# Router weights' split and 28 tiles' deviations moved from the expert stage's start into the masked attention's last steps

## The chip, the cores and the metric

One core of a Trainium2 chip runs the whole program. The metric is the device time of one execution in microseconds. The engines run side by side and wait for each other through semaphores: TensorE (PE; its weight loads are PEld), VectorE (DVE), ScalarE (ACT), GpSimd (POOL), and the queue that issues most transfers (SP).

## The reference, cut to what matters

The input is two sequences of 2048 tokens of width 512 in float32. Four blocks follow each other, each with a layer norm in front and a residual sum behind:

```python
x = x + _L0_xattn_ref(_layernorm(x), ctx, ctx, pad, ...)    # attention with rotary positions, 128 keys
x = x + _L0_ffn_ref(_layernorm(x), ...)                     # feed-forward with simulated quantisation
x = x + _L1_xattn_ref(_layernorm(x), ctx, ctx, mask, ...)   # masked attention: 16 heads of 32, 128 keys
x = x + _L1_ffn_ref(_layernorm(x), Wg, bg, We, be)          # experts
...
def _L1_ffn_ref(x, Wg, bg, We, be):
    probs = softmax(x @ Wg + bg)                 # 512 logits for each token
    idx = argmax(probs);  p = probs[idx];  e = idx % 8
    return relu(x @ We[e] + be[e]) * p           # each token goes through one of 8 experts
```

`_layernorm` subtracts the row's mean and divides by the root of the row's variance plus 1e-5.

## The kernel before, in words

The 4096 tokens are 32 tiles of 128 rows, which stay in on-chip memory (`xres`, 512 values a row and four more columns beside them). The stages run one after the other, each a `nc.Block`, and at the end of a block all engines meet at a barrier. Inside a block each engine works through its own list of instructions strictly in order. That order is written out by hand, and semaphores tie the lists together.

Float32 products are taken in three passes over a high and a low part: `hi = round(w)`, `lo = w - hi`, and `hi*hi + hi*lo + lo*hi`. ACT makes the high part (a copy into the type fp32r), DVE or POOL the low part (a subtraction).

**The masked attention** (`masked_attention_stage`, L1513) goes through the tiles in pairs, with the work of a tile spread over three steps. For a tile, PE makes the scores, DVE masks them and takes maxima, ACT takes exponentials (L1717), DVE inverts their sums (`invert`, L1820), POOL scales the probabilities in two halves (`scale`, L1675), PE turns them (L1970), ACT copies what was turned (`turned_probs`, L1711), and PE weighs the values (L1986). ACT and DVE split the result (`attn_high`, L1724; `attn_low`, L1830), PE projects it (L1909 to L1911), DVE adds it to the residual (`add_out`, L1826) and takes the row's sums for the next layer norm (`row_stats`, L1836). The last pair of tiles, 30 and 31, has two more steps behind it, in which the pipeline runs empty. At the stage's start SP loads what the router will need: the weights `wg`, the bias and some tables (`RouterAhead`, L246).

**The expert stage** (`expert_stage`, L2031) starts behind the barrier at L1640. It takes the 32 tiles one by one through the router, then 39 tiles of sorted tokens through the experts. For a router tile ACT normalises (`norm`, L2230) with the tile's deviation and shift, which stand in the columns beside the row. PE turns it (`turn`, L2481), ACT takes the high part (`take_hi`, L2237), DVE the low part (`take_lo`, L2309), and PE makes the logits: one product for the bias (L2492) and twelve with the weights' parts (L2495 to L2497). PE turns tile t+1 ahead of the logits of tile t. Behind the logits DVE finds the best expert, ACT takes the exponentials and rounds a piece of the expert weights (`weights_high`, L2252), and POOL makes their low parts.

At the start of that stage, before the change:

- SP issues the eight experts' weights (L2125), 1 MB each.
- ACT makes the high part `wg_hi` of the router weights (L2255), then normalises tiles 0 and 1.
- DVE aggregates the sums of tiles 0 to 3 into mean and variance (`deviations`, L2278 to L2282), prepares constants (L2285 to L2301: ones, a triangle, the split bias), makes the low part `wg_lo` (L2303), takes tile 0's low part (L2309), and then aggregates the 28 other tiles.
- POOL makes the deviations with a power (L2165), then a product, a copy and a negation (L2167 to L2170), for tiles 0 to 3 first and for the other 28 later.
- PE turns tiles 0 and 1 and makes the logits of tile 0 once the constants, the low part of the weights and the low part of x are there.

The lines that set this order:

```python
act.wait_ge(rstd_ready, 1 if t < TPC else 2)      # norm: ACT waits for POOL's deviations
deviations(slice(0, TPC))                         # DVE, first in the stage; TPC is 4
dve.wait_ge(wg_hi_ready, 1)                       # DVE, behind the constants
nc.vector.tensor_tensor(wg_lo[:], wg[:], wg_hi[:], ALU.subtract).then_inc(wg_lo_ready, 1)
take_lo(0)
deviations(slice(TPC, TILES))
```

Of the kernel before, what the change touches and what calls it, by code (L numbers as in the profile page):

```python
# [4 lines left out]
F32 = mybir.dt.float32  # L5
# [9 lines left out]
P = 128  # L15
# [230 lines left out]
class RouterAhead:  # L246
# [3 lines left out]
    def __init__(self, nc, whole):  # L250
# [6 lines left out]
        self.tables = nc.alloc_sbuf_tensor_at("router_tables", [P, TABLES_WIDTH], F32, offset=at[2])  # L257
        self.loaded = whole.enter_context(nc.semaphore("ld_router"))

# [5 lines left out]
def rope_attention_stage(nc, io, xres, front_offset, ident, seen, ahead):  # L265
# [8 lines left out]
    with ExitStack() as stage:  # L274
# [38 lines left out]
        ld_turning, ld_wo, act_warm = sem("ld_turning"), sem("ld_wo"), sem("act_warm")  # L313
# [114 lines left out]
        with ExitStack() as early:  # L428
# [11 lines left out]
            with nc.Block() as block:  # L440
# [39 lines left out]
                def _(act):  # L480
                    act.wait_ge(half_ready, 1)
                    nc.scalar.activation(row_scale[:, 0:1], minus_half[:, 0:1], ACT.Identity).then_inc(act_warm, 1)
# [1030 lines left out]
def masked_attention_stage(nc, io, xres, ident, seen, masked, router):  # L1513
# [5 lines left out]
    with ExitStack() as stage:  # L1519
# [118 lines left out]
        assert next_offset(nc) <= router.offset  # L1638

        with nc.Block() as block:  # L1640
# [15 lines left out]
            def _(pool):  # L1656
                nc.gpsimd.memset(minus_half[:], -0.5).then_inc(half_ready, 1)
# [26 lines left out]

                def body(n, j, b, b_before, b_next):
                    for t, s in enumerate(plan(n)):
# [7 lines left out]
                        if s["N"]:  # L1694
                            add_bias(tile + 2 * NT + 1)

# [3 lines left out]
            def _(act):  # L1700
# [45 lines left out]
                def body(n, j, b, b_before, b_next):  # L1746
                    for t, s in enumerate(plan(n)):
# [30 lines left out]
            def _(dve):  # L1778
# [58 lines left out]

                nc.vector.memset(tiny[:], 1e-9).then_inc(set_up, 1)
# [192 lines left out]
def expert_stage(nc, io, xres, front_offset, ident, seen, ahead):  # L2031
# [9 lines left out]
    with ExitStack() as stage:  # L2041
# [8 lines left out]

        we_offset = next_offset(nc)
        we = sb("we", [P, EXPERTS, KB, D])
        wg_hi_offset = next_offset(nc)
        wg_hi = sb("wg_hi", [P, KB, D], F32R)
        be = sb("be", [P, EXPERTS, D])
# [49 lines left out]
        wg_hi_ready, wg_lo_ready, constants = sem("wg_hi_ready"), sem("wg_lo_ready"), sem("constants")  # L2105
# [15 lines left out]
        with nc.Block() as block:  # L2121
# [35 lines left out]
            def _(pool):  # L2157
# [30 lines left out]
                def scatter_rows(g):  # L2188
                    pool.wait_ge(slots_ready, g + 1)
                    pool.wait_ge(rstd_ready, 2)  # L2190
# [28 lines left out]
            def _(act):  # L2219
                def norm(t):  # L2220
                    if t >= 2:
                        act.wait_ge(turned, t - 1)
                    if t < GATES:
                        act.wait_ge(rstd_ready, 1 if t < TPC else 2)
# [29 lines left out]
                act.wait_ge(ahead.loaded, 48)  # L2254
                nc.scalar.copy(wg_hi[:], wg[:]).then_inc(wg_hi_ready, 1)  # L2255
# [393 lines left out]
```

## Time and profile before

| what | value |
|---|---|
| median of three runs | 1575.21 us (1571.79 to 1577.0) |
| profiled execution, its own time | 1575.25 us |
| span of that execution, first to last instruction | 1573.4 us |
| busy: PE, DVE, ACT, POOL | 94%, 75%, 56%, 31% of the span |
| mean granted TensorE clock | 0.978 |
| PE, ACT, POOL in the masked attention's part, 917 to 1303.58 us | 358.83, 310.27, 180.24 us busy |
| PE, ACT, POOL in the expert stage, 1303.58 to 1573.4 us | 245.65, 132.40, 127.99 us busy |

Times of the trace count from the first instruction of the span. Busy shares are means over stages with different limits. What a change in one place is worth is read from that place: which engine waits there, for whom, and what else would have ended at about the same time. A granted clock of 1.00 is TensorE's full speed (2.4 GHz), 0.50 half of it.

### The profile page before, as it was taken

To read this page: it belongs to the slowest core of one execution; us is meant where nothing else is said; L and a number is where in the kernel's file an instruction comes from. 1 tells how busy PE (TensorE), PEld (TensorE's weight loads), DVE (VectorE), ACT (ScalarE), POOL (GpSimd) and SP (SyncE) were. 2 spreads that over 40 slices of the span, in tenths; PEclk is the share of its full clock that TensorE was granted. 3 is DMA by queue.
4 is the path that set the end of the run, shared out by engine and by line. 5 is a ranking of instruction groups with operands and counts; after the bars stand their busy time and mean duration, and the time that the engine had idled before them with its cause. 6 is when DMAs were issued, how large, how long until landed. Compare 5 with 4: busy or idle time off the path is not lost. (4 is left out here: it accounts for less than half of the span.)

```text
span 1573.4 us, 30700 instructions
## 1 busy us (share of the span) xinstructions
PE 1476.6 (94%) x10998; PEld 1084.1 (69%) x11022; DVE 1183.0 (75%) x2306; ACT 881.8 (56%) x2092; POOL 489.3 (31%) x436
## 2 busy tenths in 40 slices
PE   7899999999999999699998997999999978998997
PEld 5677777777777776444443466888888866776885
DVE  5677778886777665488878857888888756787775
ACT  3444444444444444456568727888888865664342
POOL 0122222222222221200003544545555424664333
PEclk9999999999999999799999998999999998999998
DMA  8411111110111101113306610000000006226541
GB/s 303 155 45 43 43 43 43 44 39 15 35 34 42 36 8 75 44 83 138 147 1 254 248 38 3 4 2 3 3 4 3 4 1 267 82 82 194 190 150 59
DMA packets 47808, 118.35 MB, mean 75 GB/s; under 512 B 9422, under 2 KB 15950, under 8 KB 46032
## 3 DMA queue, kind: packets, MB, share of 16 engines
q1 hardware_dynamic: 42016, 100.03, 18.0%
q0 software_dynamic: 5680, 16.85, 2.7%
q8 instruction: 68, 1.11, 0.3%
q14 instruction: 44, 0.36, 0.1%
HBM read 78.89 MB, written 39.80 MB: 75 GB/s over the span
## 5 line engine op out<-in xcount | busy, mean ns | idle before, releaser
L1717 ACT ACTIVATE c_probs<-c_score,c_minus_top 128x128 f32<-128x128 f32 x512 | 183.7, 423 | 1.5 <-DVE c_minus_top L1814 1.5
L1675 POOL TENSOR_TENSOR c_probs<-c_probs,c_recip 128x1024 f32<-128x1024 f32 x64 | 121.5, 1899 | 175.7 <-DVE c_recip L1820 175.7
L689 POOL TENSOR_TENSOR a_attn_lo_parts<-a_attn,a_attn_hi_parts 128x512 fp32r<-128x512 f32 x64 | 80.3, 1288 | 250.1 <-ACT a_attn_hi_parts L747 250.1
L1717 ACT ACTIVATION_READ_ACCUMULATOR c_probs<-c_score,c_minus_top 128x1 f32 x512 | 134.0, 262 | 0.0
L743 ACT COPY a_attn<-a_pv_ps 128x512 f32<-128x512 f32 x64 | 37.0, 578 | 162.6 <-PE a_pv_ps L998 162.5
L425 PE MATMUL a_bank<-a_x_hi_parts,a_wq_hi 128*128 128x256 f32 x512 | 106.6, 290 | 0.3 <-PEq L440 0.3
L2237 ACT CAST d_xT_hi<-d_turn 128x512 fp32r<-128x512 f32 x71 | 41.7, 587 | 112.0 <-PE d_turn L2481 112.0
L425 PE MATMUL a_bank<-a_x_lo_parts,a_wq_hi 128*128 128x256 f32 x512 | 102.8, 282 | 0.0
L425 PE MATMUL a_bank<-a_x_hi_parts,a_wq_lo 128*128 128x256 f32 x512 | 102.5, 282 | 0.0
L966 PE MATMUL a_bank<-a_wo_hi,a_attn_hi_parts 128*128 128x512 f32 x256 | 102.4, 400 | 0.0
L967 PE MATMUL a_bank<-a_wo_lo,a_attn_hi_parts 128*128 128x512 f32 x256 | 101.1, 395 | 0.0
L968 PE MATMUL a_bank<-a_wo_hi,a_attn_lo_parts 128*128 128x512 f32 x256 | 100.5, 393 | 0.0
L712 ACT ACTIVATE a_q<-a_bank,a_shift,a_gain 128x256 f32<-128x256 f32 x60 | 30.4, 556 | 120.6 <-PE a_bank L417 120.6
L1315 PE MATMUL b_gate<-b_xT,ahead_gateT 128*128 128x512 bf16 x338 | 89.6, 383 | 4.6 <-ACT b_xT L1193 3.9
L1217 ACT ACTIVATE b_silu<-b_gate,ahead_scale 128x512 f32<-128x512 f32 x88 | 60.2, 684 | 59.4 <-PE b_gate L1315 59.4
L1273 DVE SCALAR_TENSOR_TENSOR b_hidden<-b_up,ahead_scale,b_silu 128x512 f32<-128x512 f32 x88 | 65.7, 747 | 35.3 <-PE b_up L1315 35.2
L1315 PE MATMUL b_up<-b_xT,ahead_upT 128*128 128x512 bf16 x349 | 90.7, 382 | 0.2
L685 POOL TENSOR_TENSOR a_x_lo_parts<-a_q,a_x_hi_parts 128x512 fp32r<-128x512 f32 x30 | 40.6, 1373 | 155.3 <-ACT a_x_hi_parts L718 155.3
L425 PEld LDWEIGHTS a_bank<-a_x_hi_parts,a_wq_hi 128*128 128x128 f32 x512 | 78.8, 189 | 13.7 <-issue 7.9
L1970 PE MATMUL c_bank<-ident,c_probs 128*128 128x128 f32 x512 | 70.0, 281 | 17.3 <-POOL c_probs L1675 17.0
L1811 DVE COPY_PREDICATED_SCALAR c_score<-c_masks,c_tiny 128x1024 f32 x64 | 82.2, 1284 | 4.7 <-issue 4.6
L727 ACT ACTIVATE a_probs<-a_score_ps 128x1024 f32<-128x1024 f32 x64 | 65.8, 1028 | 34.1 <-PE a_score_ps L983 34.1
(309 smaller groups left out, 4295.3 us busy)
## 6 DMA issues: line engine op xcount, KB each, us to landing
hidden<-b_hidden SPq DMA_DIRECT2D x5, 2816.0 KB, 8.1
b_hidden<-hidden SPq DMA_DIRECT2D x5, 2816.0 KB, 10.9
xres<-in_x SPq DMA_DIRECT2D x8, 1024.0 KB, 14.4
d_we<-in_we SPq DMA_DIRECT2D x8, 1024.0 KB, 12.9
xres<-in_w_gate_up SPq DMA_DIRECT2D x7, 1024.0 KB, 5.5
d_got<-rows SPq DMA_DIRECT2D x20, 258.0 KB, 2.9
xres<-rows SPq DMA_DIRECT2D x19, 258.0 KB, 2.8
a_rot<-in_rot SPq DMA_DIRECT2D x16, 256.0 KB, 3.1
```

The source lines that it names most:

```text
L425: last = nc.tensor.matmul(out[:, i, :], w[:, k, cols], x[:, k, :], start=(j == 0 and i == 0), stop=(j == len(products) - 1 and i == 1))
L689: nc.gpsimd.tensor_tensor(of_spread(attn_lo, g), of_spread(attn, g), of_spread(attn_hi, g), ALU.subtract).then_inc(attn_lo_ready, 1)
L727: nc.scalar.activation(buf, score_ps[:, p % 2], ACT.Tanh, scale=1.0 / (DH0 ** 0.5 * GROK)).then_inc(capped, 1)
L966: nc.tensor.matmul(out, hi, w_hi, start=first, stop=False)
L967: nc.tensor.matmul(out, hi, w_lo, start=False, stop=False)
L968: return nc.tensor.matmul(out, lo, w_hi, start=False, stop=last)
L1273: nc.vector.scalar_tensor_tensor(hidden[:, n % KEPT, i, :], up_ps[:, u % RING, :], up_scale[:, i:i + 1], silu[:, u % RING, :], ALU.mult, A ...
L1315: last = nc.tensor.matmul(ps[:, u % RING, :], w[:, k, i * P:(i + 1) * P], xT[:, n % 2, k, :], start=(k == 0), stop=(k == KB - 1))
L1675: nc.gpsimd.tensor_tensor(part, part, recip[:, t % 2, heads].unsqueeze(2).to_broadcast([P, HALF, KEYS]), ALU.mult).then_inc(scaled, 1)
L1717: last = nc.scalar.activation(probs[:, t, at, :], score_ps[:, h, g, :], ACT.Exp, bias=minus_top[:, h, g:g + 1], accum_out=total[:, t, at:a ...
L1811: ch.step(nc.vector.copy_predicated(part, masks[:, j, t, :].unsqueeze(1).to_broadcast(shape), tiny[:].unsqueeze(2).to_broadcast(shape)))
L1970: last = nc.tensor.transpose(out[:, g * P:(g + 1) * P], probs[:, t % 2, QUADS * h + g, :], ident[:])
```

## The change

Three things move from the start of the expert stage to the last steps of the masked attention, all behind tile 31's own step (`tile == TILES - 1`) and ahead of the two steps in which the pipeline runs empty. ACT makes `wg_hi` behind tile 31's exponentials and first turned probabilities. DVE aggregates the 28 tiles that are complete by then (0 to 27, `EARLY`) and then makes `wg_lo`. POOL makes the deviations, shifts and token columns of these 28 tiles behind tile 31's last scaling. In the expert stage, only tiles 28 to 31 (`LATE`) are left to aggregate, behind the first low part, and the waits for the moved pieces go. `wg_hi` gets a fixed place in memory that the masked attention no longer reads by then, and small buffers (`router_early`) are set aside below the router's. POOL fills one more constant at the masked attention's start, and one semaphore that nothing waited for is dropped.

```diff
@@ masked_attention_stage, gpsimd
+                def early_deviations():
+                    ch = Chain(pool, router.pool_step)
+                    pool.wait_ge(router.loaded, 48)
+                    pool.wait_ge(router.var_ready, 1)
+                    rstd = xres[:, EARLY, COL_RSTD]
+                    ch.step(nc.gpsimd.tensor_tensor(rstd, rstd, router.minus_half[:, EARLY], ALU.pow))
+                    ch.wait()
+                    ch.step(nc.gpsimd.tensor_tensor(router.shifted[:, EARLY], xres[:, EARLY, COL_MEAN], rstd, ALU.mult))
+                    ch.wait()
+                    nc.gpsimd.tensor_copy(xres[:, EARLY, COL_TOKEN], router.table("token")[:, EARLY])
+                    nc.gpsimd.tensor_scalar(xres[:, EARLY, COL_SHIFT], router.shifted[:, EARLY], -1.0, None, ALU.mult)
...
+                        if isinstance(tile, int) and tile == TILES - 1:
+                            early_deviations()
@@ masked_attention_stage, scalar
                         if "PT0" in s:
                             for h in (0, 1):
                                 turned_probs(here(f"PT{h}").full, here(f"PT{h}").out, h)
+                        if isinstance(tile, int) and tile == TILES - 1:
+
+                            act.wait_ge(router.loaded, 48)
+                            nc.scalar.copy(router.wg_hi[:], router.wg[:]).then_inc(router.wg_hi_ready, 1)
@@ masked_attention_stage, vector
+                def early_moments(o):
+
+                    dve.wait_ge(freed["dve"], o.emptied[1])
+                    for t in range(router.EARLY):
+                        ch.step(nc.vector.bn_aggr(router.mv[:, t, :], seen.stats[:, t, :]))
+                    ch.wait()
+                    ch.step(nc.vector.tensor_copy(xres[:, EARLY, COL_MEAN], router.mv[:, EARLY, 0]))
+                    ch.wait()
+                    nc.vector.tensor_scalar(xres[:, EARLY, COL_RSTD], router.mv[:, EARLY, 1], LN_EPS, None, ALU.add).then_inc(router.var_ready, 1)
...
+                        if isinstance(tile, int) and tile == TILES - 1:
+                            early_moments(use(n, j, t, "O"))
+                            dve.wait_ge(router.wg_hi_ready, 1)
+                            nc.vector.tensor_tensor(router.wg_lo[:], router.wg[:], router.wg_hi[:], ALU.subtract)
@@ expert_stage, gpsimd
                 pool.wait_ge(var_ready, 1)
-                deviations(slice(0, TPC))
-                pool.wait_ge(var_ready, 2)
-                deviations(slice(TPC, TILES))
+                deviations(LATE)
@@ expert_stage, scalar
                     if t < GATES:
-                        act.wait_ge(rstd_ready, 1 if t < TPC else 2)
+                        if t >= LATE.start:
+                            act.wait_ge(rstd_ready, 1)
...
-                act.wait_ge(ahead.loaded, 48)
-                nc.scalar.copy(wg_hi[:], wg[:]).then_inc(wg_hi_ready, 1)
                 norm(0)
@@ expert_stage, vector
-                deviations(slice(0, TPC))
                 nc.vector.memset(ones[:], 1.0).then_inc(constants, 1)
...
-                dve.wait_ge(wg_hi_ready, 1)
-                nc.vector.tensor_tensor(wg_lo[:], wg[:], wg_hi[:], ALU.subtract).then_inc(wg_lo_ready, 1)
...
                 take_lo(0)
-                deviations(slice(TPC, TILES))
+                deviations(LATE)
@@ expert_stage, tensor
                     if t == 0:
                         pe.wait_ge(constants, CONSTANTS)
-                        pe.wait_ge(wg_lo_ready, 1)
```

The first place is DVE's list at the end of the masked attention, from tile 31's last inversion of sums (`c_recip`) to the barrier's branch; `c_bank` holds projected rows, `seen_stats` the row sums. Before:

```order
L1820 RECIPROCAL c_recip<-c_total 128x8
L1826 TENSOR_TENSOR xres<-c_bank,xres 128x512
L1830 TENSOR_TENSOR c_attn_lo_parts<-c_bank,c_attn_hi_parts 128x512
L1836 BN_STATS seen_stats<-xres 128x6
L1826 TENSOR_TENSOR xres<-c_bank,xres 128x512
L1836 BN_STATS seen_stats<-xres 128x6
L1640 UNCONDITIONAL_BRANCH
```

The same place of DVE's list in the changed kernel, whose line numbers are higher:

```order
L1850 RECIPROCAL c_recip<-c_total 128x8
L1872 BN_AGGR router_early<-seen_stats 128x2 x28
L1874 COPY xres<-router_early 128x28
L1876 TENSOR_SCALAR xres<-router_early 128x28
L1933 TENSOR_TENSOR router_wg_lo<-router_wg,router_wg_hi 128x2048
L1856 TENSOR_TENSOR xres<-c_bank,xres 128x512
L1860 TENSOR_TENSOR c_attn_lo_parts<-c_bank,c_attn_hi_parts 128x512
L1866 BN_STATS seen_stats<-xres 128x6
L1856 TENSOR_TENSOR xres<-c_bank,xres 128x512
L1866 BN_STATS seen_stats<-xres 128x6
L1651 UNCONDITIONAL_BRANCH
```

28 aggregations, a copy, an addition and the weights' low part now stand ahead of tile 30's residual addition.

The second place is DVE's list in the expert stage, from the last constant (`d_origin`) to tile 1's low part (the second `d_xT_lo`). Before:

```order
L2301 MEMSET d_origin 1x1
L2303 TENSOR_TENSOR router_wg_lo<-router_wg,d_wg_hi 128x2048
L2309 TENSOR_TENSOR d_xT_lo<-d_turn,d_xT_hi 128x512
L2278 BN_AGGR d_early<-seen_stats 128x2 x28
L2280 COPY xres<-d_early 128x28
L2282 TENSOR_SCALAR xres<-d_early 128x28
L2309 TENSOR_TENSOR d_xT_lo<-d_turn,d_xT_hi 128x512
```

The same stretch of DVE's list in the changed kernel:

```order
L2344 MEMSET d_origin 1x1
L2350 TENSOR_TENSOR d_xT_lo<-d_turn,d_xT_hi 128x512
L2322 BN_AGGR d_early<-seen_stats 128x2 x4
L2324 COPY xres<-d_early 128x4
L2326 TENSOR_SCALAR xres<-d_early 128x4
L2350 TENSOR_TENSOR d_xT_lo<-d_turn,d_xT_hi 128x512
```

The first low part of x follows the constants directly, and four tiles' moments are left behind it where 28 stood; the four that stood ahead of the constants are gone.

The third place is ACT's list across the barrier: `c_probsT` are turned probabilities, `d_xn` the normalised rows. Before:

```order
L1717 ACTIVATE c_probs,c_total<-c_score,c_minus_top 128x128 x4
L1711 COPY c_probsT<-c_bank 128x512 x4
L1724 CAST c_attn_hi_parts<-c_bank 128x512
L1640 UNCONDITIONAL_BRANCH
L2218 UNCONDITIONAL_BRANCH
L2255 CAST d_wg_hi<-router_wg 128x2048
L2230 ACTIVATE d_xn<-xres 128x512 x2
L2237 CAST d_xT_hi<-d_turn 128x512 x2
```

ACT's list across the same barrier in the changed kernel:

```order
L1743 ACTIVATE c_probs,c_total<-c_score,c_minus_top 128x128 x4
L1737 COPY c_probsT<-c_bank 128x512 x2
L1803 CAST router_wg_hi<-router_wg 128x2048
L1737 COPY c_probsT<-c_bank 128x512 x2
L1750 CAST c_attn_hi_parts<-c_bank 128x512
L1651 UNCONDITIONAL_BRANCH
L2263 UNCONDITIONAL_BRANCH
L2276 ACTIVATE d_xn<-xres 128x512 x2
L2283 CAST d_xT_hi<-d_turn 128x512 x2
```

The router weights' high part has moved from the head of the expert stage to a place between the second and the third of tile 31's four turned pieces.

## Rows read from the trace of the kernel before

**Rows 1.** Windows view: stretch, its length, busy us (instructions) by engine, clock, DMA.

```profile
1284.63:1289.85 5.22, 1.09 (x8) 0.86 (x9) 1.49 (x3) 3.92 (x18) 3.78 (x2) 0.89 0.00 0
1301.87:1308.09 6.22, 0.00 (x1) 0.00 (x1) 5.50 (x20) 2.77 (x3) 2.61 (x6) 0.81 0.51 146
1310.61:1316.18 5.57, 5.57 (x13) 4.32 (x14) 2.77 (x31) 0.78 (x2) 3.22 (x1) 0.51 1.04 402
1316.54:1319.62 3.08, 3.08 (x17) 2.48 (x15) 1.96 (x5) 2.80 (x6) 2.25 (x5) 1.00 1.05 410
```

**Rows 2.** Chain of waits across the barrier: start us, us, engine, tile, line.

```profile
1303.63 0.39 DVE d_early L2278 x4
...
1307.22 0.82 ACT d_xn L2230
...
1308.09 1.13 PE d_turn L2481 x4
...
1309.24 0.59 ACT d_xT_hi L2237
...
1309.86 0.70 DVE d_xT_lo L2309
...
1310.61 0.79 PE d_out L2492
```

**Rows 3.** Timeline of DVE, 1287 to 1313: start, us, line, op; idle before.

```profile
1287.62 0.20 DVE L1820 RECIPROCAL c_recip<-c_total 128x8 f32<-128x8 f32 x1
1296.40 0.69 DVE L1826 TENSOR_TENSOR xres<-c_bank,xres 128x512 f32<-128x512 f32 x1 [8.57 <-PE c_bank L1911]
1298.05 0.69 DVE L1830 TENSOR_TENSOR c_attn_lo_parts<-c_bank,c_attn_hi_parts 128x512 fp32r<-128x512 f32 x1 [0.96 <-ACT c_attn_hi_parts L1724]
...
1304.38 0.17 DVE L2285 MEMSET d_ones<- 128x128 bf16 x1
...
1307.13 0.06 DVE L2301 MEMSET d_origin<- 1x1 f32 x1
1307.22 2.29 DVE L2303 TENSOR_TENSOR router_wg_lo<-router_wg,d_wg_hi 128x2048 fp32r<-128x2048 f32 x1
...
1310.47 1.95 DVE L2278 BATCH_NORM_AGGREGATE d_early<-seen_stats 128x2 f32<-128x6 f32 x28
...
1312.68 0.19 DVE L2282 TENSOR_SCALAR xres<-d_early 128x28 f32<-128x28 f32 x1
```

**Rows 4.** Timeline of ACT, 1287 to 1307 us.

```profile
1287.36 1.19 ACT L1711 COPY c_probsT<-c_bank 128x512 f32<-128x512 f32 x2
1291.00 0.59 ACT L1711 COPY c_probsT<-c_bank 128x512 f32<-128x512 f32 x1 [2.45 <-PE c_bank L1970]
...
1303.60 1.90 ACT L2255 CAST d_wg_hi<-router_wg 128x2048 fp32r<-128x2048 f32 x1 [5.58 <-PEq L1640]
```

**Rows 5.** Timeline of POOL, 1287 to 1319 us.

```profile
1287.90 1.90 POOL L1675 TENSOR_TENSOR c_probs<-c_probs,c_recip 128x1024 f32<-128x1024 f32 x1 [1.39 <-DVE c_recip L1820]
...
1312.96 4.87 POOL L2165 TENSOR_TENSOR xres<-xres,d_early 128x28 f32<-128x28 f32 x1 [5.77 <-DVE xres L2282]
...
1318.37 0.32 POOL L2170 TENSOR_SCALAR xres<-d_early 128x28 f32<-128x28 f32 x1
```

**Rows 6.** Timeline of POOL and DVE at 633 us, in the rotary attention.

```profile
633.55 5.10 POOL L704 TENSOR_TENSOR ahead_rstd<-ahead_rstd,a_minus_half 128x30 f32<-128x30 f32 x1 [0.99 <-DVE ahead_rstd L165]
...
633.69 0.19 DVE L169 TENSOR_TENSOR seen_top<-seen_top,seen_low 128x30 f32<-128x30 f32 x1
```

**Rows 7.** POOL's bias additions and scalings: min/median/max ns, first and last start.

```profile
L1669 POOL TENSOR_TENSOR xres<-xres,masked_bo x32: 1267/1285/3437, 932.1 to 1237.4; 128x512 f32<-128x512 f32 x24, 128x512 f32 x8
...
L1675 POOL TENSOR_TENSOR c_probs<-c_probs,c_recip x64: 1896/1899/1902, 949.7 to 1287.9; 128x1024 f32<-128x1024 f32 x64
```

**Rows 8.** Landing of the first two weight transfers (L2125, from 1303.6 and 1304.0 us).

```profile
DMA to landing us min/median/max: 5.9/6.9/8.0
```

**Rows 9.** Timeline of PE: tile 31's second turned half.

```profile
1289.85 1.97 PE L1970 MATMUL c_bank<-ident,c_probs 128*128 128x128 f32 x8 [2.19 <-POOL c_probs L1675]
```

More of the change, by code:

```diff
@@ L246, with __init__ @@
 class RouterAhead:
-    def __init__(self, nc, whole):
+    EARLY = TILES - TPC
+    def __init__(self, nc, whole, wg_hi_offset):
         widths = [-(-width // 8) * 8 for width in (KB * D, ROW, TABLES_WIDTH)]
@@ L257, in __init__ @@
         self.tables = nc.alloc_sbuf_tensor_at("router_tables", [P, TABLES_WIDTH], F32, offset=at[2])
+        self.wg_hi_offset = wg_hi_offset
+        self.wg_hi = nc.alloc_sbuf_tensor_at("router_wg_hi", [P, KB, D], F32R, offset=wg_hi_offset)
+        self.below = self.offset - 16 * TILES
+        early = nc.alloc_sbuf_tensor_at("router_early", [P, 4 * TILES], F32, offset=self.below)
+        self.mv = early[:, 0:2 * TILES].rearrange("p (t c) -> p t c", c=2)
+        self.minus_half, self.shifted = early[:, 2 * TILES:3 * TILES], early[:, 3 * TILES:4 * TILES]
         self.loaded = whole.enter_context(nc.semaphore("ld_router"))
+        self.wg_hi_ready, self.var_ready, self.pool_step = (whole.enter_context(nc.semaphore("router_" + x)) for x in ("wg_hi", "var", "pool_step"))
     def table(self, name, parts=P):
@@ L312, in rope_attention_stage @@
         ld_small, ld_ctx, ld_wk, ld_wv = sem("ld_small"), sem("ld_ctx"), [sem("ld_wk0"), sem("ld_wk1")], sem("ld_wv")
-        ld_turning, ld_wo, act_warm = sem("ld_turning"), sem("ld_wo"), sem("act_warm")
+        ld_turning, ld_wo = sem("ld_turning"), sem("ld_wo")
         ld_wq, ld_x0, ld_x = sem("ld_wq"), sem("ld_x0"), sem("ld_x")
@@ L481, in _ @@
                     act.wait_ge(half_ready, 1)
-                    nc.scalar.activation(row_scale[:, 0:1], minus_half[:, 0:1], ACT.Identity).then_inc(act_warm, 1)
+                    nc.scalar.activation(row_scale[:, 0:1], minus_half[:, 0:1], ACT.Identity)
                     act.wait_ge(ld_turning, 48)
@@ L1637, in masked_attention_stage @@
         HALF = H1 // 2
-        assert next_offset(nc) <= router.offset
+        assert next_offset(nc) <= router.below
+        EARLY = slice(0, router.EARLY)
         with nc.Block() as block:
@@ L1656, in _ @@
             def _(pool):
+                nc.gpsimd.memset(router.minus_half, -0.5)
                 nc.gpsimd.memset(minus_half[:], -0.5).then_inc(half_ready, 1)
@@ L2049, in sem @@
             return stage.enter_context(nc.semaphore("d_" + name))
+        be = sb("be", [P, EXPERTS, D])
+        wg_hi_offset = next_offset(nc)
+        assert wg_hi_offset == ahead.wg_hi_offset
+        sb("wg_hi", [P, KB, D], F32R)
+        wg_hi = ahead.wg_hi
         we_offset = next_offset(nc)
         we = sb("we", [P, EXPERTS, KB, D])
-        wg_hi_offset = next_offset(nc)
-        wg_hi = sb("wg_hi", [P, KB, D], F32R)
-        be = sb("be", [P, EXPERTS, D])
         xn = sb("xn", [P, 2, D])
@@ L2104, in expert_stage @@
         ld_we, ld_be = [sem("ld_we0"), sem("ld_we1")], sem("ld_be")
-        wg_hi_ready, wg_lo_ready, constants = sem("wg_hi_ready"), sem("wg_lo_ready"), sem("constants")
+        constants = sem("constants")
+        LATE = slice(ahead.EARLY, TILES)
         var_ready, rstd_ready, pool_step, dve_step = sem("var_ready"), sem("rstd_ready"), sem("pool_step"), sem("dve_step")
@@ L2189, in scatter_rows @@
                     pool.wait_ge(slots_ready, g + 1)
-                    pool.wait_ge(rstd_ready, 2)
+                    pool.wait_ge(rstd_ready, 1)
                     if g >= 1:
@@ L2376, in each @@
                         return x.unsqueeze(1).to_broadcast([1, n, EXPERTS])
-                    dve.wait_ge(rstd_ready, 2)
+                    dve.wait_ge(rstd_ready, 1)
                     ch.wait()
@@ L2563, in build_program @@
         ahead = Ahead(nc, whole)
-        router = RouterAhead(nc, whole)
+        router = RouterAhead(nc, whole, next_offset(nc) + 4 * EXPERTS * D)
         masked = MaskedAhead(nc, whole, front_offset, MASKED_OFFSET)
```

## The prediction

> **What bounds the kernel now.** I read the page first: the span is 1573.4 us inside a profiled execution of 1575.25 us, so 1.85 us lie around it, and the median of the three timed runs (1575.21 us) is the same time within 0.04 us. I work against the profiled execution. TensorE is nearly always at work, so a change on other engines pays only where TensorE stands idle for them. The stretches come next: before the expert stage TensorE has no work from 1301.87 to 1308.09 us, 6.22 us long [rows 1]. That is the place of the change.
>
> The chain of waits says what fills that gap [rows 2]. The barrier releases the engines at 1303.6. DVE takes four tiles' moments, POOL makes deviations of them, and only then ACT normalises tile 0, at 1307.22. PE turns it at 1308.09, ACT copies the high part from 1309.24 to 1309.83, DVE takes the low part from 1309.86, and the first router matmul starts at 1310.61. From there on the chain is the stage's own work to the end of the kernel, and none of it waits for a fixed moment except the expert weights' transfers (below). So the question is: how much earlier does the matmul of 1310.61 start, and does anything ahead of the barrier get later?
>
> The third view is the timeline of DVE, ACT and POOL around the masked attention's end. It shows the holes: DVE is free from 1287.82 (1287.62 + 0.20) to 1296.40 [rows 3], ACT from 1288.55 (1287.36 + 1.19) to 1291.00 [rows 4], POOL from 1289.80 (1287.90 + 1.90) to the barrier [rows 5].
>
> **The change part by part.**
>
> *Work put into the holes.* DVE, from 1287.82: 28 aggregations, a copy and an add, which took from 1310.47 to 1312.87 (1312.68 + 0.19), that is 2.40 us, where they stood before [rows 3]; they end at 1290.22. ACT, from 1288.55: the high part of the router weights, 1.90 us [rows 4], to 1290.45. Behind it stand the last turned probabilities, which PE hands over at 1291.00, so 0.55 us are to spare. DVE, from 1290.45: the low part, 2.29 us [rows 3], to 1292.8. Behind it stand tile 30's residual addition, due at 1296.40, and the later low parts of the attention: 3.6 us to spare. POOL, from about 1290.3: the power, product, copy and negation for 28 tiles, 5.73 us where they stood (1312.96 to 1318.37 + 0.32) [rows 5], to about 1296.0, with the barrier 7 us away. PE's instructions are the same. I put all of this at 0. If the cover on ACT were gone altogether, PE's next product would come 1.90 − 0.55 = 1.35 us late.
>
> *Two engines on one memory port.* What the trace does not show is the 28-tile power beside the 2.29 us subtraction. From one side: under the 5.10 us power of 30 tiles in an earlier stage, a subtraction of DVE with two SBUF operands, begun 0.14 us later, took 0.19 us, so nothing held it [rows 6]. From the other: POOL's bias additions take 1.29 us in the median, but one took 3.44 [rows 7], 2.15 us more. That is a price for a POOL operation that stands beside a long DVE one, and POOL has 7 us for it. I take 0, as the first row is the same operation.
>
> The Trainium skill (SBUF — State Buffer, section "Who interferes with whom") says that a VectorE instruction with two SBUF inputs and a GpSimd instruction that reads SBUF exclude each other, and that the second waits for the whole of the first. The 3.44 us row agrees [rows 7], the 0.19 us row does not [rows 6]. By that rule the subtraction would wait for the power (1290.3 + 4.87), end at about 1297.5, and push the addition of 1296.40 to 1298.1; the next operation is due at 1298.05 [rows 3], so the sum below would be 0.1 us smaller.
>
> *What goes from the start of the expert stage.* ACT's 1.90 us copy goes and tile 0's deviation is there already, so ACT normalises tile 0 at 1303.60 instead of 1307.22, and the high part ends 2.61 us later (1307.22 to 1309.83) [rows 2], at 1306.21. On DVE the four aggregations with copy and add go, and the constants start at 1303.63 instead of 1304.38. They last to 1307.19 (1307.13 + 0.06), that is 2.81 us [rows 3], so now they end at 1306.44. The 2.29 us low part behind them is gone as well. The first low part of x therefore starts at about 1306.47, where it stood at 1309.86: **3.39 us earlier**. What is late next is no longer POOL but DVE's constants, by 0.23 us over ACT. The other removals (24 fewer aggregations behind the first low part, 4.87 us of power on POOL) lie beside the first logits, which fill PE from 1310.61 to 1316.18 [rows 1], and I cost them at nothing.
>
> *The clock of the first logits.* The first tile of logits takes 5.57 us at a granted clock of 0.51, that is the 1.2 GHz level; the next takes 3.08 at 1.00 [rows 1]. So the clock costs 2.49 us there. After the change PE turns tile 0 at 1304.47 (1303.60 + 0.87, as 1308.09 stands behind 1307.22), so it idles 2.6 us, turns two tiles, idles again and starts the logits at 1307.22 (1306.47 + 0.75, as 1310.61 behind 1309.86): 5.35 us behind 1301.87. The nearest row is the stretch from 1284.63 to 1289.85: 5.22 us with only 1.09 us of transposes (x8) in it, and the granted clock fell within it (mean 0.89) [rows 1]. The new gap is about as long and holds eight transposes too, so I take the same fall and the same 5.57 us. The bounds: 2.49 us gained if the clock holds, 2.49 us lost if the second tile's logits run at 1.2 GHz as well.
>
> *The weights behind it.* ACT rounds the first expert's weights only behind the first logits, which would end at 1316.18 − 3.39 = 1312.8. The two transfers that it waits for were issued by 1304.0 and land 8.0 us later at most [rows 8], by 1312.0. They stay covered, by 0.8 us and by what ACT does in between.
>
> **Sum:** 0 + 0 − 3.39 + 0 = −3.39 us, so 1575.25 − 3.39 = **1571.8 us**.
>
> **The rivals.**
>
> *The clock holds.* The logits start at 1307.2 and take 3.08 us: 1575.25 − 3.39 − 2.49 = 1569.4. For it: the gap of 6.22 us with nothing in it [rows 1] is cut into one of 2.6 us and a shorter one. Against it: the stretch with 1.09 us of work in 5.22 us, in which the clock fell although its second gap was 2.19 us [rows 9] and so its first 1.94 (5.22 − 1.09 − 2.19). The Trainium skill (TensorE: Matmul & The Clock Gate, section "HAM oscillation — how this bites in real kernels") puts the fall down to idle gaps beyond a certain length; the gaps that are left here are shorter than that, so by that rule the clock holds. The stretch just named, whose gaps were shorter still, does not agree.
>
> *Part is given back.* The first logits start earlier but stay at 1.2 GHz for longer, through the second tile (up to 2.49 us), or ACT's copy is in the way of the last turned probabilities (up to 1.35 us). At the far end: 1575.25 − 3.39 + 2.49 = 1574.3. For it: the 0.55 us of slack on ACT is the thinnest of all. Against it: PE's own order does not change, and ACT's copy took 1.90 us with all the others at work.
>
> *POOL's last scaling starves (slower).* The scaling of tile 31's second half starts at 1287.90, and PE's next transposes wait for it. From 1287.82 DVE now works without a break until 1292.8. If that kept POOL from its operands, the scaling would end 4.95 us later, and the kernel would come to 1575.25 − 3.39 + 4.95 = 1576.8; it is slower from 3.39 us of delay on. For it: the bias addition of 3.44 us. Against it: all 64 scalings took 1.896 to 1.902 us [rows 7], whatever DVE did beside them, and the aggregations have one operand.
>
> *The change does not do what it says.* Tile 0 is ready early, but the first matmul stays where it was because something else in the gap ends last: 1575.2. For it: only that the end of this gap hangs on DVE's chain of constants, which I move as one piece. Against it: those constants wait for nothing but each other and a load issued at the masked attention's start, and ran without a gap before.
>
> **How the numbers follow.** Forecast (1570.5 to 1573) 0.60; clock holds 0.15; part given back 0.14; starved scaling 0.05; no effect 0.06. The three runs of before span 1571.79 to 1577.0, so the median of a few runs moves by a microsecond or two by itself. 0.3% (4.73 us) is about what a measurement of this kernel can tell from no change: faster means under 1570.5, slower over 1579.9. The clock rival is faster by that measure in four cases of five (0.12); the forecast lies 1.3 us short of it and gets there by scatter in about one of four (0.15): 0.27. Slower needs the starved scaling and scatter on top: 0.03. The rest is 0.70. The range takes in the clock's two bounds, 1569.4 and 1574.3, with some scatter: 1568.6 to 1574.9. It leaves out the starved scaling and the edge of no effect.
>
> **What would show it.** Right: PE's idle stretch ahead of the stage's first logits shrinks by about 3.4 us, with eight transposes inside; the first low part of x starts about 2.8 us behind the barrier, directly behind the constants; the wait of ACT for POOL's deviation is gone; the barrier stands where it stood; the last scaling takes 1.90 us; the first logits take 5.57 us. Wrong: logits at 3.08 us (clock); turned probabilities of tile 31 that start behind ACT's copy and not behind PE; a longer last scaling; tile 30's addition that starts behind DVE's low part; or an equal gap ended by another engine.

## The result

The changed kernel takes 1572.88 us (median of 20 runs, 1568.42 to 1576.07), the kernel before, timed in the same rounds, 1575.82 us (median of 20, 1571.79 to 1579.37). The ratio is 0.9982 with a 95% interval of 0.9973 to 0.999: 2.9 us faster, under the 0.3% that count as a difference here. The forecast was 1571.8 us with no difference as the likeliest outcome, from −3.39 us.

| what | before | after |
|---|---|---|
| profiled execution, its own time | 1575.25 us | 1568.42 us |
| span of that execution | 1573.4 us | 1566.6 us |
| mean granted TensorE clock | 0.978 | 0.981 |
| barrier (POOL's first instruction behind it) to first router matmul | 7.02 us | 3.69 us |
| last scaling's start to barrier | 15.68 us | 14.43 us |
| first tile of logits | 5.57 us | 4.84 us |

The chain of waits of the changed kernel across the barrier (start us, us, engine, tile, line), which answers to [rows 2]:

```profile
1302.08 0.10 issue
1302.18 0.17 DVE d_ones L2328
...
1304.46 0.42 DVE d_bg_parts L2343
1304.89 0.05 issue
1304.94 0.06 DVE d_origin L2344
1304.99 0.03 issue
1305.03 0.70 DVE d_xT_lo L2350
1305.73 0.04 issue
1305.77 0.79 PE d_out L2532
```

Where POOL, ACT, PE and ACT again stood, there is now one engine: DVE goes through its constants from the barrier to 1305.00 and takes the low part at once. ACT and PE run beside it, as the timeline of these two shows (start, us, engine, line, operation; in brackets the idle time before and what ended it):

```profile
1302.10 1.52 ACT L2276 ACTIVATE d_xn<-xres 128x512 f32<-128x512 f32 x2 [5.59 <-PEq L1651]
1302.97 1.97 PE L2522 MATMUL d_turn<-ident,d_xn 128*128 128x128 f32 x8 [2.61 <-ACT d_xn L2276]
1304.12 0.59 ACT L2283 CAST d_xT_hi<-d_turn 128x512 fp32r<-128x512 f32 x1 [0.50 <-PE d_turn L2522]
...
1305.77 0.79 PE L2532 MATMUL d_out<-d_bg_parts,d_ones_r 128*128 128x512 f32 x1 [0.83 <-DVE d_xT_lo L2350]
```

ACT no longer waits for POOL: it normalises tile 0 at the barrier and has the high part at 1304.71, 0.29 us ahead of DVE. What was moved ahead of the barrier stands in the holes. The same timeline around tile 31's last turned probabilities, which answers to [rows 3 to 5]:

```profile
1287.49 1.91 DVE L1872 BATCH_NORM_AGGREGATE router_early<-seen_stats 128x2 f32<-128x6 f32 x28
1287.65 1.90 POOL L1687 TENSOR_TENSOR c_probs<-c_probs,c_recip 128x1024 f32<-128x1024 f32 x1 [1.38 <-DVE c_recip L1850]
1288.05 2.05 ACT L1803 CAST router_wg_hi<-router_wg 128x2048 fp32r<-128x2048 f32 x1
...
1290.00 4.86 POOL L1702 TENSOR_TENSOR xres<-xres,router_early 128x28 f32<-128x28 f32 x1 [0.45 <-DVE xres L1876]
1290.13 2.29 DVE L1933 TENSOR_TENSOR router_wg_lo<-router_wg,router_wg_hi 128x2048 fp32r<-128x2048 f32 x1 [0.28 <-ACT router_wg_hi L1803]
1290.76 0.59 ACT L1737 COPY c_probsT<-c_bank 128x512 f32<-128x512 f32 x1 [0.65 <-PE c_bank L2014]
...
1294.88 0.69 DVE L1856 TENSOR_TENSOR xres<-c_bank,xres 128x512 f32<-128x512 f32 x1 [2.46 <-PE c_bank L1955]
```

ACT's copy ends at 1290.10 and the next turned probabilities still wait 0.65 us for PE. DVE's low part ends at 1292.42, and tile 30's addition still waits 2.46 us for PE. The last scaling takes its 1.90 us.

The windows of the changed kernel (stretch, its length, busy us and instructions of PE, its weight loads, DVE, ACT and POOL, granted clock, DMA) from the last scaling to the barrier, on to the first router matmul, and through the first tile of logits; the last one answers to the third of [rows 1]:

```profile
1287.65:1302.08 14.43, 9.32 (x64) 7.24 (x64) 7.80 (x35) 4.21 (x6) 7.54 (x5) 0.88 0.00 1
1302.08:1305.77 3.69, 1.97 (x8) 1.57 (x8) 3.31 (x14) 2.90 (x5) 0.16 (x2) 0.59 0.72 185
1305.77:1310.61 4.84, 4.84 (x13) 3.80 (x14) 1.17 (x7) 0.50 (x1) 1.64 (x4) 0.61 1.02 386
```

And windows of the kernel before: from the last scaling to the barrier, a stretch among the expert products, and everything behind the first logits; the last line is the changed kernel's window behind its first logits:

```profile
1287.90:1303.58 15.68, 10.58 (x64) 8.14 (x64) 3.37 (x5) 2.41 (x5) 1.90 (x1) 0.78 0.00 1
1455.80:1459.30 3.50, 3.50 (x11) 2.69 (x10) 2.62 (x5) 0.00 (x0) 1.37 (x3) 0.52 0.53 159
1316.18:1573.40 257.22, 238.10 (x1206) 192.62 (x1204) 194.58 (x468) 127.10 (x233) 122.16 (x154) 0.98 0.41 141
1310.61:1566.60 255.99, 236.82 (x1206) 191.37 (x1204) 194.63 (x468) 127.01 (x233) 119.60 (x150) 0.98 0.43 148
```

The spans of the two profiled executions differ by 6.8 us, twice the forecast. From the barrier to the first matmul it is 3.33 us. Before the barrier the same 64 matmul instructions take 1.25 us less, at a clock of 0.88 instead of 0.78, and the first logits take 0.73 us less, at 0.61 instead of 0.51. Of the rest, 0.25 us lie ahead of the last scaling (1287.90 and 1287.65) and 1.23 behind the first logits, where PE is busy 1.28 us less on the same 1206 instructions. The second window of before, 3.50 us at a clock of 0.52, is a stretch that loses such an amount, and the same products of the changed kernel show none like it. The question for the experiments is which of these belong to the change and which to the clock of one execution.

### The profile page after: what moved, and what is told of

It reads as the page before. It is cut to its first block and busy times, and to the rows that moved or that the text cites. A ratio compares the mean times of both kernels' runs of the same rounds, so it can differ in the third digit from the quotient of the medians.

```text
span 1566.6 us, 30676 instructions
## 1 busy us (share of the span) xinstructions
PE 1473.1 (94%) x10998; PEld 1081.3 (69%) x11022; DVE 1183.8 (76%) x2306; ACT 880.9 (56%) x2092; POOL 488.0 (31%) x437
## 6 DMA issues: line engine op xcount, KB each, us to landing
xres<-in_x SPq DMA_DIRECT2D x8, 1024.0 KB, 14.3
```

## The experiments

Each version was timed in turn with the kernel before on one chip; that kernel's median was 1573.8, 1573.5 and 1575.9 us in the three groups, so ratios are compared and not times across groups. Diffs are against the changed kernel and show only the lines that matter.

**Deviations moved, the weights' split back at the expert stage's start.**

```diff
@@ expert_stage, scalar
+                act.wait_ge(ahead.loaded, 48)
+                nc.scalar.copy(wg_hi[:], wg[:]).then_inc(wg_hi_ready, 1)
                 norm(0)
@@ expert_stage, vector, behind the constants
+                dve.wait_ge(wg_hi_ready, 1)
+                nc.vector.tensor_tensor(wg_lo[:], wg[:], wg_hi[:], ALU.subtract).then_inc(constants, 1)
```

> Only the 28 tiles' deviations are moved; the router weights' high and low part stand at the start of the expert stage again. Measured in the trace from the barrier's release to the first router matmul: 7.03 us in the kernel before (1303.58 to 1310.61), 3.69 in the changed one (1302.08 to 1305.77). My theory: this stretch is the longer of two chains, ACT's (what stands ahead of the first normalisation, then 2.61 us) and DVE's (what stands ahead of the first low part), so the two halves of the change do not add. Here ACT copies 1.90 us first and ends its high part at about 4.4; DVE has 2.8 us of constants and then 2.29 us of low weights, to 5.2. So the first router matmul stands at 5.9 to 6.0 us, 1.1 us earlier than before, where the whole change gives 3.34. Rival (the halves add, and POOL's chain was the whole wait): with POOL's chain gone the stretch is 3.7 to 4.0 us. Time: 1.1 us under before by my theory, about 3 by the rival.

Measured: ratio 0.9999 (0.9988 to 1.0009), and the timeline behind its barrier at 1312.11:

```profile
1312.12 1.90 ACT L2295 CAST router_wg_hi<-router_wg 128x2048 fp32r<-128x2048 f32 x1 [5.56 <-PEq L1651]
1313.93 1.52 ACT L2270 ACTIVATE d_xn<-xres 128x512 f32<-128x512 f32 x2
...
1315.05 2.29 DVE L2342 TENSOR_TENSOR router_wg_lo<-router_wg,router_wg_hi 128x2048 fp32r<-128x2048 f32 x1
...
1317.26 0.68 DVE L2348 TENSOR_TENSOR d_xT_lo<-d_turn,d_xT_hi 128x512 fp32r<-128x512 f32 x1
...
1318.00 0.79 PE L2530 MATMUL d_out<-d_bg_parts,d_ones_r 128*128 128x512 f32 x1 [1.23 <-DVE d_xT_lo L2348]
```

From the barrier to the first matmul 5.89 us. POOL is out of the chain, but the low part of the weights stands behind DVE's constants and ends last. In the profile this half is worth 7.02 − 5.89 = 1.13 us. The interval of the ratio has room for that and for nothing, but not for the 3 us of the rival.

**The split moved, the deviations back.** Here POOL's power for tiles 0 to 3 and DVE's four aggregations stand behind the barrier again, and those of tiles 4 to 31 behind the first low part, as before.

```diff
@@ expert_stage, vector
+                deviations(slice(0, TPC))
                 nc.vector.memset(ones[:], 1.0).then_inc(constants, 1)
...
                 take_lo(0)
-                deviations(LATE)
+                deviations(slice(TPC, TILES))
```

> Only the router weights' split is moved; all deviations are made in the expert stage as before. My theory: ACT's first normalisation still waits for POOL's deviation of the first four tiles, so the stretch from the barrier to the first router matmul stays at 7.0 us and the time is that of before within noise; this half alone is worth nothing, and together with the other it is worth 2.2 us more than the other alone. Rival (4.2 us of weights' work taken off two engines pays by itself): the stretch falls to about 4.7 us (7.03 less the 2.29 of the low part) and the time by about 2 us.

Measured: ratio 0.9993 (0.9984 to 1.0002), barrier at 1304.36:

```profile
1308.08 1.52 ACT L2274 ACTIVATE d_xn<-xres 128x512 f32<-128x512 f32 x2 [9.28 <-POOL xres L2214]
...
1310.71 0.69 DVE L2349 TENSOR_TENSOR d_xT_lo<-d_turn,d_xT_hi 128x512 fp32r<-128x512 f32 x1 [2.66 <-ACT d_xT_hi L2281]
...
1311.46 0.79 PE L2531 MATMUL d_out<-d_bg_parts,d_ones_r 128*128 128x512 f32 x1 [0.55 <-DVE d_xT_lo L2349]
```

7.10 us, nothing gained: ACT waits for POOL's deviation, and DVE waits 2.66 us for ACT. The interval of the ratio has room for the rival's 2 us; the chain does not. So in the profiles the two halves are worth 1.13 and −0.08 us alone and 3.33 us together. Each shortens one of two chains that end at the same low part.

**Four constants behind the first low part.** If DVE's constants are what ends last now, fewer of them ahead give back what ACT's chain leaves, about 0.25 us. Four of the eight (`ones`, `carry`, `base`, `origin`) are not needed for the first logits.

```diff
@@ expert_stage, vector
-                nc.vector.memset(ones[:], 1.0).then_inc(constants, 1)
-                nc.vector.memset(carry[:], 0.0).then_inc(constants, 1)
...
                 take_lo(0)
+                nc.vector.memset(ones[:], 1.0).then_inc(constants, 1)
+                nc.vector.memset(carry[:], 0.0).then_inc(constants, 1)
+                nc.vector.tensor_copy(base[:], ahead.table("base")).then_inc(constants, 1)
+                nc.vector.memset(origin[:, EXPERTS:], float(NO_ROW)).then_inc(constants, 1)
@@ expert_stage, tensor
-                        pe.wait_ge(constants, CONSTANTS)
+                        pe.wait_ge(constants, 4)
```

> The changed kernel, with four of DVE's eight constants (two fills, one cast, one single value, none of them read by the first logits) moved behind the first low part of x. My theory: in the changed kernel DVE's constants are what ends last, some 0.25 us behind ACT's high part; here the stretch from the barrier to the first router matmul falls from 3.69 to about 3.45 us, and the first low part waits for ACT instead of following a constant. Rival (ACT's chain is late already): it stays at 3.69. The time can't show 0.25 us.

Measured: barrier 1303.35, first matmul 1306.70, so 3.35 us, 0.34 less. The low part did not wait for ACT as expected: it started at 1305.95, 0.03 us behind the last constant ahead of it, because the transposes took 1.36 us here instead of 1.97 and ACT was early. In a second profile (below), with transposes of 1.97 us, ACT's high part ended last, at 1310.57 against 1310.50 for the constants, and the stretch was 3.41 us.

But the ratio was 0.9969 (0.9959 to 0.9979), a gain beside the changed kernel that 0.34 us don't explain. Once more, beside the changed kernel itself (at the end), it was 0.9985 (0.9974 to 0.9995), no better than that. The first figure went with the clock: the mean granted clock of its eight runs was 0.980 to 0.982, that of the twelve later ones 0.975 to 0.979. The reading of a single group would have misled here.

**ACT's copy made twice**, to use up the cover that the prediction called the thinnest.

```diff
@@ masked_attention_stage, scalar
                             nc.scalar.copy(router.wg_hi[:], router.wg[:]).then_inc(router.wg_hi_ready, 1)
+                            act.wait_ge(router.wg_hi_ready, 1)
+                            nc.scalar.copy(router.wg_hi[:], router.wg[:]).then_inc(router.wg_hi_ready, 1)
@@ masked_attention_stage, vector
-                            dve.wait_ge(router.wg_hi_ready, 1)
+                            dve.wait_ge(router.wg_hi_ready, 2)
```

> The changed kernel, with ACT's high part of the router weights made twice in a row in the hole of the masked attention. Theory of the prediction: the hole has 0.55 us to spare, so about 1.3 us of the second copy (1.90) come through to PE: the barrier stands about 1.3 us later behind the start of tile 31's last scaling (14.43 us in the changed kernel, 1287.65 to 1302.08, of which up to 1.5 us hang on PE's clock). Rival: the turned probabilities that stand behind the copy are needed only by the product that follows PE's output projection of tile 30, which PE is still busy with for more than 2 us, so the cover is longer than the hole: ACT's copies start 1.3 us later and nothing else moves, barrier at the same distance at the same clock.

Measured: 1573.36 us in a single run, and the timeline (last scaling at 1292.80):

```profile
1295.28 1.90 ACT L1805 CAST router_wg_hi<-router_wg 128x2048 fp32r<-128x2048 f32 x1
...
1297.08 1.07 ACT L1737 COPY c_probsT<-c_bank 128x512 f32<-128x512 f32 x2
...
1299.04 0.39 PE L1955 MATMUL c_bank<-c_wo_hi,c_attn_hi_parts 128*128 128x512 f32 x1
...
1299.84 1.08 PE L2032 MATMUL c_bank<-c_probsT,c_vals 128*32 128x128 f32 x32
```

The turned probabilities now do start late, directly behind ACT's second copy, and nothing comes of it: the last scaling to the barrier takes 14.34 us (14.43 with one copy). PE has tile 30's output product to do first, and only `1299.84` needs them, 1.69 us after they are there (1297.08 + 1.07). ACT's real cover was over 3 us, not 0.55: the second copy used 1.90 us of it, and 1.69 us were left on PE's side. On DVE, whose low part now ran from 1297.21 to 1299.50, 0.45 us were left until tile 30's addition (1299.95) and 0.97 us of waiting behind that addition.

**Matmuls that fill PE's gaps.** The other open point was the clock. Three versions add matmuls whose results nobody reads: 3 at the expert stage's start and 4 behind the first transposes; 6 and 7 ahead of the turned halves of tile 31; and all of these together, with 5 more at the masked attention's end and the four constants behind.

```diff
@@ expert_stage, tensor (first version)
+                def fill(n):
+                    for _ in range(n):
+                        nc.tensor.matmul(out_ps[:, RING - 1, :], wg_hi[:, 0, 0:P], wg_hi[:, 0, :], start=True, stop=True)
+
+                fill(3)
                 turn(0)
...
                         turn(t + 1)
+                    if t == 0:
+                        fill(4)
@@ masked_attention_stage, tensor (second version)
                         if "PT2" in s:
+                            if isinstance(tile, int) and tile == TILES:
+                                fill(begin(here("PT2")), 7)
...
                         if "PT0" in s:
+                            if isinstance(tile, int) and tile == TILES - 1:
+                                fill(begin(here("PT0")), 6)
```

> The changed kernel, with seven matmuls added at the start of the expert stage whose result is written over later: three ahead of tile 0's transposes and four between tile 1's transposes and the first logits. They fill the wait in which the granted clock falls. Theory (the clock that the first logits find is set by the pauses ahead of them): the first logits, which took 4.84 us in the changed kernel's profile and 5.57 in the one before, take 3.1 to 3.3 us, the stretch from the barrier to the first logits stays at 3.7 us, and the median falls by about 1.8 to 2.5 us under the changed kernel. Rival (the clock comes back only after a long stretch of full logits, whatever stands ahead): the first logits stay at 4.8 to 5.6 us and the time does not move, or grows by some tenths where the filling delays the logits.

> The changed kernel, with 13 filling matmuls in the masked attention's end: six ahead of tile 31's first turned half and seven ahead of its second, where PE waits 1.9 and 2.2 us for POOL's scaling. Theory: the clock no longer falls there; tile 31's second eight transposes take 1.1 us instead of 1.97, and the distance from the start of POOL's last scaling to the barrier falls from 14.43 us (changed kernel's profile) to about 12.8 to 13.1. The first logits are as before. Time: 1.3 to 2.6 us under the changed kernel. Rival: the filling matmuls stand in PE's way, or the clock falls all the same: distance 14.4 us or more, and no gain in time.

> Both fillings, five more filling matmuls behind the masked attention's last product, and the four constants moved behind the first low part. Theory: the gains add, since they lie in different places: 1.3 to 2.6 us of the attention's end, 1.8 to 2.5 us of the first logits and 0.35 us of the constants, so 3.5 to 5.5 us under the changed kernel and about 0.4% under the kernel before. Rival (only one of the two falls is worth anything, as a clock that is kept at the first place falls at the second anyway): no more than 2.6 us under the changed kernel.

Measured, first version: ratio 0.9985 (0.9973 to 0.9997). Its windows from the barrier to the first logits, and the first logits:

```profile
1304.33:1308.02 3.69, 3.10 (x16) 1.98 (x16) 3.32 (x14) 3.40 (x5) 0.16 (x2) 1.00 0.67 185
1308.02:1311.12 3.10, 3.10 (x13) 2.50 (x14) 1.16 (x7) 0.00 (x0) 1.65 (x4) 1.00 0.97 365
```

The wait is the same 3.69 us, the clock stays at 1.00 (2.4 GHz), and the logits take 3.10 us where the changed kernel's took 4.84. Second version: ratio 0.9984 (0.9974 to 0.9995); its window from the last scaling to the barrier:

```profile
1288.00:1301.06 13.06, 9.33 (x70) 6.76 (x69) 7.79 (x35) 4.11 (x6) 7.54 (x6) 1.00 0.00 1
```

13.06 us at 1.00, against 14.43 at 0.88, with six more matmuls in it. Its first logits still fell to 0.56 (5.18 us), as nothing filled the gap ahead of them. The ratios of these two alone do not stand out from the changed kernel's 0.9982, so the gains in time that were expected of them were not seen there. All together: ratio 0.996 (0.9944 to 0.9976), and the three windows from the last scaling, the barrier and the first logits:

```profile
1288.17:1301.25 13.08, 10.51 (x76) 7.71 (x74) 7.80 (x35) 4.11 (x6) 7.53 (x5) 1.00 0.00 1
1301.25:1304.61 3.36, 3.09 (x16) 1.97 (x16) 3.10 (x9) 3.18 (x5) 0.16 (x2) 1.00 0.50 173
1304.61:1307.73 3.12, 3.12 (x13) 2.50 (x14) 1.41 (x11) 0.23 (x1) 1.64 (x4) 1.00 1.03 378
```

19.56 us in sum, where the changed kernel takes 22.96 (14.43 + 3.69 + 4.84).

**The changed kernel and three of these versions side by side** on one chip, to compare them without the difference between groups:

> The changed kernel itself, beside the variants below on one chip. The time gained against the kernel before was 0.18% in 20 runs. Theory: 0.1 to 0.3% under before again, as the 3.34 us of the stretch behind the barrier are there in every execution and the rest of a run's time hangs on the granted clock. Rival: on this chip the two are the same (ratio 0.9995 to 1.0005), and what was seen first was the chance mix of clocks.

> The changed kernel with four constants behind the first low part, beside the changed kernel on one chip. Theory: its gain is 0.35 us, so its median lies within 1 us of the changed kernel's, and the 0.31% under before of the first timing were in part the mix of clocks. Rival: the order of the constants does more than its 0.35 us: 1.5 us or more under the changed kernel.

> The filling at the expert stage's start, beside the changed kernel on one chip. In the trace the first logits fell from 4.84 to 3.10 us; in time the ratio to before (0.9985) was that of the changed kernel. Theory: the gain is real and about 1.7 us, so the median lies 0.7 to 2.7 us under the changed kernel's of this call. Rival: what the filling saves is given back later in the stage: medians within 0.5 us.

> All fillings and the constants behind, beside the changed kernel on one chip. Theory: 3.5 to 5.5 us under the changed kernel of this call, 0.35 to 0.5% under before. Rival (only one fall counts): up to 2.6 us under the changed kernel.

| version | median (runs) | ratio to before | last scaling to barrier | barrier to first matmul | first logits |
|---|---|---|---|---|---|
| changed kernel | 1572.98 (11) | 0.9982 (0.9973 to 0.9991) | 14.36 | 3.68 | 4.83 |
| four constants behind | 1573.51 (12) | 0.9985 (0.9974 to 0.9995) | 14.48 | 3.41 | 5.01 |
| fillings at the start | 1570.19 (5) | 0.9959 (0.9945 to 0.9972) | 14.39 | 3.69 | 3.10 |
| all of it | 1567.82 (5) | 0.9948 (0.9935 to 0.996) | 13.06 | 3.35 | 3.11 |

The result of the change repeats: 0.9982 again. The version with all of it beats both kernels: here it is 5.2 us under the changed kernel and 8.1 us under the one before, and in the earlier group it was 7.7 us under the one before. The fillings at the start are 2.8 us under the changed kernel, more than the 1.73 us by which their logits are shorter, but with five runs. Between the two groups the fillings at the start read 0.9985 and 0.9959, with the same 3.10 us of logits in both; that is how far a ratio of this kernel wanders, and in the profiles the tail took 15.71 us in the one and 14.39 in the other.

That last pair also bears on the 1.25 us ahead of the barrier. In ten profiles the tail holds no fillings (before, the changed kernel twice, and seven of the versions above); it took 14.3 to 14.5 us in five of them and 15.7 to 15.8 in the other five. The granted clock was 0.88 in the first five and 0.78 in the others. The same code falls on both sides: the four constants took 15.66 and 14.48, the fillings at the start 15.71 and 14.39. And at the lower clock the tail is as long with the moved work in it (15.66 and 15.71) as without it (15.68), as the window of the four constants shows beside that of before:

```profile
1287.69:1303.35 15.66, 10.56 (x64) 8.15 (x64) 7.78 (x35) 4.20 (x6) 7.53 (x5) 0.78 0.00 1
```

So a difference of this size comes from the clock and not from the moved work. Whether the execution or the chip decides on the clock stays open, as both pairs of the same code ran on different chips. Whether the change also shifts how often the clock rises early stays open: there is one profile of the kernel before. The wait behind the barrier, in contrast, came out as 3.68 or 3.69 us in all six profiles that have the whole change and all its constants ahead.

## Why the prediction was right, and where its sizes were off

- **What bounds the stretch.** It said that the chain across the barrier sets the end and that PE's gap there is the place. The gap went from 7.02 to 3.69 us, and the end came earlier.
- **Work put into the holes costs 0.** Right: every moved piece is followed by idle time of its engine, and at the same clock the tail took 15.66 and 15.71 us with them and 15.68 without. The size of ACT's cover was wrong, though. I took 0.55 us, the time to the next piece on ACT, and priced its loss at 1.35 us. With 1.90 us of ACT's work added the barrier did not move. The step that failed is "PE's next product would come late": the next product in PE's order does not read those probabilities, and I should have followed the waiting from ACT's late piece to the PE instruction that needs it.
- **DVE's constants are the next to be late, by 0.23 us over ACT.** Measured 0.29. The low part was forecast 3.39 us earlier; it and the first matmul behind it came 3.33 us earlier against the barrier. Taking four constants away gave 0.34 and 0.27 us in two profiles.
- **The clock of the first logits.** The mechanism was right and the size off. The clock did fall (0.50 in the transposes, 0.59 from the barrier to the first logits), so the rival in which it holds is out. So is the Trainium skill's rule (TensorE: Matmul & The Clock Gate, section "HAM oscillation — how this bites in real kernels") as I applied it: PE's gaps were 2.61 and 0.83 us, shorter than the idle length which that page names, and the clock was lost all the same. But I wrote 5.57 us for the logits, and they took 4.83 and 4.84 in the two profiles of the changed kernel. The term "0" for the clock should have been −0.7, with a spread: over the profiles without fillings at the start, the first logits took from 4.62 to 5.71 us. The split alone, whose wait is that of before, took 5.56; but 5.71 is a version with the whole change in it, so not every execution gains here.
- **The weights' transfers stay covered.** Right. ACT starts to round the first expert's weights at 1313.11, directly behind its exponentials (1313.02 + 0.19); I had 1312.8 from the logits' end.
- **The starved scaling and no effect** are out: the 64 scalings took 1.894 to 1.899 us, and the first matmul did move. (By its own rows the starved scaling would have ended 4.9 us later, not 4.95: 1287.90 to 1292.8.) Nothing was given back in the second tile either: behind its turn its logits took 3.12 us at a clock of 1.00, against 3.08 before.
- **The time.** 1572.88 us against 1571.8; 0.57 of the 1.1 us between them is the base, which was 1575.82 in 20 runs and not 1575.25. By the profiles of the two kernels the change is worth 3.33 us behind the barrier plus 0.73 in the clock of the logits, 4.06 in sum, and the two medians differ by 2.9 us in both groups. The interval of the ratio reaches from 1.6 to 4.3 us, so the time alone does not tell these figures apart; the terms rest on the profiles. The 6.8 us between the two profiled executions would have been the wrong number to go by: some 2.7 us of it (1.25, 0.25 and 1.23) lie where the code's work is the same and the clock is not, and 0.73 are the logits' clock.

## What to carry to other kernels

Where two chains of different engines meet at one instruction, look for both before moving work out of either: in the profiles the halves of this change were worth 1.1 and 0 us, and 3.3 together. The slack of a moved piece ends at the instruction that reads what is delayed, not at the next piece on its engine. And a difference of a few microseconds between two profiled executions has to be split at places where the code is the same in both; what differs there is the clock. The 20 runs of the changed kernel alone span 7.65 us, more than the change.

## What the runs showed of the hardware

TensorE lost its full clock around short gaps. In the changed kernel it stood idle for 2.61 us, in which the granted clock averaged 0.95; the eight transposes behind that ran at 0.50 (1.2 GHz), as these two windows show, and the logits, 0.83 us behind the transposes, at a mean of 0.61:

```profile
1300.36:1302.97 2.61, 0.00 (x1) 0.00 (x1) 2.08 (x8) 0.87 (x2) 0.16 (x2) 0.95 0.00 0
1302.97:1304.94 1.97, 1.97 (x8) 1.57 (x8) 1.82 (x6) 1.24 (x2) 0.00 (x0) 0.50 0.89 175
```

Behind the same idle stretch, but with the fillings in the tail ahead of it, the transposes took 1.82 us, so the fall came a little later there. With matmuls put into the gaps the clock stayed at 1.00 and the logits took 3.10 us. Together with the four constants, fillings at three places of one stretch gave 3.4 us of 23 in the profiles and 5.2 us in the median, more than the change itself.
